# Moving the token work of a fused vision kernel to other slots of its timetable

## The chip, the cores and the metric

The kernel runs on one core of one Trainium2 chip. The metric is the time of one execution on the device in microseconds. The engines are TensorE (PE in the profile; PEld is its weight load), VectorE (DVE), ScalarE (ACT), GpSimd (POOL) and SyncE (SP, the queue from which plain DMAs are issued).

## The reference

The input is 64 images of 64x64 pixels with 3 channels. Three parts follow one another:

```python
h = layer_norm(x @ fc0_w + fc0_b)               # 32 channels per pixel
for i in range(4):                              # the tower: four spectral layers
    h = spectral_conv(h, w1, w2) + conv(h)      # 2-D Fourier transform, 24x12 modes mixed, back
    h = layer_norm(h)
    if i < 3: h = gelu(h)
h = fc3(gelu(fc2(gelu(fc1(h)))))                # one value per pixel
h = layernorm(h + attention(h))                 # a row of 64 values is one token
h = layernorm(h + ffn(h))                       # product-key memory, see below
```

After the tower an image is 64 tokens of width 64, 4096 tokens in all. The last part (`ffn`) finds for each token and each of 8 heads the 16 best of 4096 key pairs (a top-16 over each of two lists of 64 keys, A and B, then a top-16, C, over 50 sums of them), takes a softmax of the 16 scores, gathers 16 rows of 128 floats (key and value) from a table in HBM, sums them with these weights, and runs a causal attention of 8 heads over the tokens of each image.

## The kernel before

**Tower.** The images are worked in 8 groups of 8. Each group passes five stages. Stages 0 to 3 have 16 steps of 512 pixels (convolution and inverse transform, layer norm, gelu, transpose; `STEP_SLOTS`, lines 378 to 390 for TensorE), 9 drains in which the same pipeline empties, and then the mode phases "f3", "mix", "ts", "hi" and "t3" (lines 403 to 462): small matmuls that fill PSUM banks by turns, emptied by ScalarE (even ones, lines 568 to 587) and VectorE (odd ones, lines 712 to 723). The mixing part is "mix": six chunks (line 425), four copies from each bank (lines 572 and 716). A phase starts when both engines have emptied the phase before it. The last stage has the three dense layers (`fc1_step`, `fc2_step`, `fc3_step`). The 38 slots of each of stages 0 to 3 and the 26 of the last make 178 slots per group.

**Token work.** 128 tokens make a tile: 4 tiles a group, 32 in all. Its events are issued from `slot()`, which every engine calls at the same places of its own program, so that the order on each engine is the order of the slots: tower work of the slot, then the events that the table has put there. For each tile there are events before the gather (PRE: "hT" to "sub", then "pick0eq" to "pick2sum", which make the row numbers; "expw" and "norm" make the weights), the gather, scaling and summing of 8 heads, and the events after it (POST: "h1Tq" to "store"). `hin` (line 1075) asks SyncE's queue for the 128 tokens that "hT" transposes. Top-16 is `top16` (lines 1249, 1251, 1253: max, find, drop).

**Gathers.** GpSimd is not in the table: it issues 16 indirect DMAs a head (line 1094), in the order of the heads, as soon as the tile's row numbers are there (`s_idx`, line 1335) and one of the two row buffers (`GB = 2`) is free, that is when the head before last has been summed (`s_ws`, line 1358). "scale" (line 1204) is done on ScalarE in four parts a head, four rows each, and waits for the DMAs of its part; "fold" (line 1348) and "sum" (lines 1354 and 1358) are VectorE's and halve 16 rows to one.

**The timetable.** `tile_events` (line 884) gives every event of a tile a due time, in units in which a tile takes one and a group four. `slot_ends` (line 902) says when, on the same scale, each slot ends, from a weight for each sort of slot. Two such scales exist: `TIME` for scaling, folds and sums and `ROOM` for all other events. `timetable` (line 918) puts each event into the first slot that ends after its due time, not before the event ahead of it in its chain, with at most three non-sum events a slot and TensorE's jobs (`JOBS`) in slots of their own. The orders of group 0, group 1, all later groups and the tail (`ORDER_0`, `ORDER_1`, `ORDER_G`, `ORDER_T`) are cut from that table. In group 0 there is no token work; in the tail, after the last tower stage, the rest of the token work runs with no tower work between. Scaling of a tile starts nearly two tiles after its `hin`.

Of the kernel before, what the change touches and what calls it, by code (L numbers as in the profile page):

```python
# [813 lines left out]
def lay_out(a):  # L814
# [17 lines left out]
    for g in range(2):  # L832
# [18 lines left out]
TILES = 4  # L851
HEADS, NK, TOPK, DIM = 8, 64, 16, 64
# [12 lines left out]
PARTS = 4  # L865
# [3 lines left out]
PRE = (["hT", "qkv", "att", "ctx", "res1", "ln1", "h1T", "qpk", "sim0"] + ["A" + x for x in TOP] + ["sim1"]  # L869
       + ["B" + x for x in TOP] + ["best", "index"] + ["C" + x for x in TOP] + ["sub"]  # L870
       + ["pick%d%s" % (n, x) for n in range(3) for x in ("eq", "mul", "sum")])
JOBS = ["hT", "qkv", "att", "ctx", "res1", "h1T", "qpk", "sim0", "sim1",
        "h1Tq", "qT", "kT", "s0", "s1", "pT0", "o0", "pT1", "o1", "oT", "res2"]
POST = [("h1Tq", 1.9), ("qT", 2.0), ("kT", 2.2), ("s0", 2.3), ("s1", 2.4), ("expa", 2.65), ("pT0", 2.69),
        ("o0", 2.73), ("pT1", 2.77), ("o1", 2.81), ("oT", 2.85), ("res2", 2.88), ("ln2", 2.91), ("store", 2.97)]
LINKS = {"ln1": 11, "best": 2, "index": 1, "sub": 1, "norm": 2, "o0": 1, "o1": 1, "ln2": 11}


def links(kind):

    return 1 if kind[0] in "ABC" or kind[0:4] == "pick" else LINKS.get(kind, 0)


def tile_events(tile):


    start, end = 0.04, 0.88
    events = [(start - 0.03, "hin")]
    events += [(start + (end - start) * n / len(PRE), kind) for n, kind in enumerate(PRE)]
    events += [(0.69, "expw"), (0.73, "norm")]  # L890
    for u in range(HEADS):
        for p in range(PARTS):
            events.append((0.97 + (u + (p + 1) / PARTS) / HEADS, "scale%d%d" % (u, p)))
        events += [(0.99 + (u + 1) / HEADS, "fold%d" % u), (1.0 + (u + 1) / HEADS, "sum%d" % u)]
    events += [(at, kind) for kind, at in POST]
    return [((tile + TILES) * UNIT + round(at * UNIT), kind, tile) for at, kind in events]


EVENTS = sorted((e for tile in range(GROUPS * TILES) for e in tile_events(tile)), key=lambda e: e[0])


def slot_ends(per_step, per_drain, rsqrt, modes, last):


    steps = [rsqrt if i % 4 == 3 else per_step for i in range(STEPS)] + [per_drain] * LAG_W
    modes = [modes[name] for name in MODE_SLOTS for _ in MODE_SLOTS[name]]
    final = [last[0]] * LAG_T2 + [last[1]] * (STEPS - LAG_T2) + [last[2]] * (LAG_T2 + 3)
    ends = np.cumsum((steps + modes) * LAYERS + final)
    return [round(x) for x in ends / ends[-1] * TILES * UNIT]


TIME = slot_ends(3.5, 2.5, 3.5, {"f3": 3.0, "mix": 4.0, "ts": 5.0, "hi": 4.0, "t3": 4.0}, (3.0, 5.6, 3.5))
ROOM = slot_ends(1.0, 2.0, 0.2, {"f3": 0.7, "mix": 3.5, "ts": 0.5, "hi": 0.7, "t3": 0.7}, (1.0, 1.5, 2.0))
SLOTS = len(TIME)
JOB_SLOTS = ([True] * STEP_SLOTS + [False] * sum(len(at) for at in MODE_SLOTS.values())) * LAYERS + [True] * LAST_SLOTS


def timetable():
# [3 lines left out]
    for at, kind, tile in EVENTS:  # L922
        sums = kind[0:4] in ("fold", "scal") or kind[0:3] == "sum"
        g, part = divmod(at, TILES * UNIT)
        ends = TIME if sums else ROOM
        s = min(g, GROUPS) * SLOTS + (next(n for n, end in enumerate(ends) if part < end) if g < GROUPS else 0)
# [25 lines left out]
def slot_order(g):  # L952


    slots, jobs, count = [[] for _ in range(SLOTS)], 0, 0
    for s, at, kind, tile in TABLE:
        if s // SLOTS == g:
            slots[s % SLOTS].append((kind, tile - TILES * g, jobs))
            jobs += kind in JOBS
            count += links(kind)  # L960
    return slots, jobs, count
# [472 lines left out]
```

How the kernel before makes its waits and increments, by code:

```python
        def layer_norm(g, st):  # L163
            sp.wait_ge(s_h, g * (STAGES * STEPS) + st * STEPS)
            sp.nop(nofuse=True)
            sp.dma_start(lnc[:, :], d["ln"][bass.ds(st * P, P), 0:2]).then_inc(s_ln, 16)
# [1 line left out]
        def conv_bias(g, st):  # L169
            sp.wait_ge(s_h, g * (STAGES * STEPS) + st * STEPS + 1)
            sp.nop(nofuse=True)
            sp.dma_start(dcc[:, :], d["ln"][bass.ds(st * P, 32), :]).then_inc(s_dcc, 16)
# [5 lines left out]
        def mixed(g, st, n):  # L179
            sp.wait_ge(s_bF, g * B_GROUP + st * B_FWD + B_MIX + n + 1)
            sp.nop(nofuse=True)
# [1 line left out]
        def store_rows(g, n):  # L184
            sp.wait_ge(s_o3, g * PAIRS + n + 1)
            sp.nop(nofuse=True)
            for i in (2 * n, 2 * n + 1):
                q, r = i // 8, i % 8
                for k in range(4):
                    dst = hs[bass.ds(g * 8 + 4 * q + k, 1), 8 * (r // 2) * P:8 * (r // 2 + 1) * P]
                    dst = dst.rearrange("p (j f x) -> p f j x", f=2, x=P)[:, r % 2]
                    row = 64 * (i % 2) + 32 * (k // 2) + k % 2
                    src = o3[row:row + 1, (n % 2) * BANK:(n % 2 + 1) * BANK]
                    sp.dma_start(dst, src.rearrange("p (j x) -> p j x", x=P)).then_inc(s_out[n % 2], 16)
# [1 line left out]
        def tower(g, slots, ahead=True):  # L196
# [22 lines left out]
                if n % 8 == 1 and n > 8 and ahead:  # L219
                    q = n // 8 - 1
                    sp.wait_ge(s_fc1, g * (PAIRS * 8) + 32 * (q + 1))
                    sp.nop(nofuse=True)
```

## Time and profile before

| | us |
|---|---|
| runs of the kernel | 6726.67, 6715.39, 6725.14 |
| median | 6725.14 |
| the profiled execution | 6705.22 |
| its span | 6703.4 |
| mean granted TensorE clock in it | 0.782 |

The profile is of one execution. Its page gives for each engine the busy time and the share of the span, and digits for 40 equal slices of it (9 is 90% busy or more). A view by windows gives, for a stretch of the span, its length, then each engine's busy time with the number of instructions, the clock granted to TensorE as a share of 2.4 GHz, the share of time that the DMA engines moved data, and GB/s. The columns in that order are: us, PE, PEld, DVE, ACT, POOL, PEclk, DMA share, GB/s. Stages begin with the first square of step 0 (line 494), mode phases with the first matmul of line 407, mixing parts with the first matmul of line 425 and end with the first of line 437.

### The profile page before, as it was taken

What the parts mean: (1) busy time and instruction counts of PE and PEld (TensorE: products, weight loads), DVE (VectorE), ACT (ScalarE), POOL (GpSimd) and SP (SyncE); (2) the same over time, 40 slices, a digit from 0 to 9 for tenths busy, and PEclk for the clock granted to TensorE, in tenths of its full rate; (3) what the DMA queues carried; (4) which work ended last, traced back from release to release, by engine and by line L of the source; (5) the groups of instructions that cost most, each with busy time, mean ns of one, the idle gap of its engine ahead of it and who ended that gap; (6) DMA issues with size and microseconds to landing.
All of it is one profiled execution on the core that took longest, in us unless ns stands there. A gap on an engine that the chain in (4) does not pass through costs nothing.

```text
span 6703.4 us, 135996 instructions
## 1 busy us (share of the span) xinstructions
PE 4853.9 (72%) x44522; PEld 3797.2 (57%) x44522; DVE 4538.7 (68%) x14790; ACT 4032.3 (60%) x9688; POOL 4097.4 (61%) x4100
## 2 busy tenths in 40 slices
PE   8888787887777787788878787788778877711111
PEld 7865666476645676376655676377655766311111
DVE  5555777687767767688767867688776777744441
ACT  5555566766666666766667666766657666733322
POOL 0000576676666776576766776577766766577775
PEclk9898788888887788878888888878788877955555
DMA  1000122122212222122212222122212222112211
GB/s 41 23 15 19 51 64 60 51 63 60 59 53 63 62 63 60 51 61 60 64 51 56 69 62 60 44 68 62 62 52 53 70 61 59 40 53 52 52 52 42
DMA packets 182079, 362.72 MB, mean 54 GB/s; under 512 B 88000, under 2 KB 90048, under 8 KB 181184
## 3 DMA queue, kind: packets, MB, share of 16 engines
q0 software_dynamic: 131072, 268.70, 15.3%
q1 hardware_dynamic: 50256, 84.79, 4.1%
q8 instruction: 376, 6.16, 0.4%
q14 instruction: 375, 3.07, 0.2%
HBM read 351.10 MB, written 2.10 MB: 53 GB/s over the span
## 4 chain that ended last, share of the span: by engine, by line
PE 32%; DVE 27%; issue 14%; POOL 14%; ACT 9%; SPq 1%; DMA 1%; DVEq 1%; ACTq 0%; POOLq 0%
POOL ffn L1094 14%; PE psum L437 4%; PE psum L447 3%; DVE ffn L1251 3%; PE psum L312 3%; PE psum L407 3%; DVE dk L716 2%; PE psum L283 2%; ACT ffn L1204 2%; PE psum L296 2%; DVE pl L662 2%; PE psum L275 2%; DVE ffn L1249 2%; PE psum L284 2%; PE psum L425 2%
## 5 line engine op out<-in xcount | busy, mean ns | idle before, releaser
L1094 POOL DMA_INDIRECT ffn<-in_kv,ffn x4096 | 4097.2, 1000 | 2569.9 <-issue 1941.3
L1204 ACT ACTIVATE ffn<-ffn 128x128 f32<-128x128 f32 x4096 | 1299.6, 393 | 689.1 <-DMA ffn<-in_kv,ffn 686.4
L623 DVE TENSOR_REDUCE ssq<-sq 128x16 f32<-128x512 f32 x640 | 437.1, 683 | 439.2 <-ACT yz L497 411.9
L494 ACT ACTIVATE sq<-psum 128x512 f32<-128x512 f32 x640 | 379.9, 594 | 480.7 <-PE psum L284 270.1
L283 PEld LDWEIGHTS psum<-wconv,h 128*128 128x128 f32 x4096 | 551.5, 207 | 153.2 <-issue 88.7
L283 PE MATMUL psum<-wconv,h 128*128 128x128 f32 x4096 | 606.4, 295 | 29.3 <-ACT yz L497 28.1
L296 PEld LDWEIGHTS psum<-cst,yz 128*128 128x128 f32 x2560 | 311.7, 151 | 518.0 <-DVE yz L654 252.6
L1348 DVE TENSOR_TENSOR ffn<-ffn 128x1024 f32<-128x1024 f32 x256 | 313.0, 1223 | 420.6 <-ACT ffn L1204 406.5
L296 PE MATMUL psum<-cst,yz 128*128 128x128 f32 x2560 | 438.7, 298 | 214.3 <-DVE yz L654 154.4
L425 PE MATMUL psum<-xg,wm 32*64 32x32 f32 x18432 | 485.5, 273 | 135.4 <-DVE dk L716 62.8
L312 PE MATMUL psum<-cst,pl 128*128 128x96 f32 x4096 | 560.5, 284 | 14.3 <-DVE pl L662 14.3
L425 PEld LDWEIGHTS psum<-xg,wm 32*64 32x64 f32 x18432 | 466.6, 200 | 161.5 <-issue 158.5
L284 PE MATMUL psum<-xg,cst 96*128 96x512 f32 x1024 | 550.2, 620 | 0.0
L312 PEld LDWEIGHTS psum<-cst,pl 128*128 128x128 f32 x4096 | 529.9, 203 | 19.0 <-issue 12.4
L572 ACT ACTIVATE dk<-psum 32x192 f32<-32x192 f32 x768 | 372.0, 484 | 172.6 <-PE psum L425 157.5
L716 DVE COPY dk<-psum 32x192 f32<-32x192 f32 x768 | 366.6, 477 | 142.2 <-PE psum L425 114.7
L654 DVE TENSOR_TENSOR yz<-yz,rs 128x512 f32<-128x512 f32 x640 | 437.4, 683 | 2.2
L662 DVE COPY pl<-psum 128x512 f32<-128x512 f32 x512 | 349.4, 685 | 123.5 <-PE psum L312 120.5
L504 ACT ACTIVATE h<-psum,lnc 128x512 f32<-128x512 f32 x512 | 398.2, 778 | 43.5 <-PE psum L296 40.4
L497 ACT ACTIVATE yz<-psum 128x512 f32<-128x512 f32 x640 | 379.3, 593 | 0.0
L437 PE MATMUL psum<-cst,dk 128*96 128x64 f32 x1536 | 253.7, 368 | 160.8 <-DVE dk L716 100.5
L1186 ACT ACTIVATE ffn<-psum 128x512 f32<-128x512 f32 (+1 forms) x352 | 167.3, 475 | 335.8 <-DVE ffn L1282 147.6
(145 smaller groups left out, 8905.8 us busy)
## 6 DMA issues: line engine op xcount, KB each, us to landing
wm<-in_modes SPq DMA_DIRECT2D x192, 384.0 KB
ffn<-in_kv,ffn POOLq DMA_INDIRECT x4096
tower<-pl SPq DMA_DIRECT2D x512, 2.0 KB
h<-in_x SPq DMA_DIRECT2D x64, 48.0 KB
ffn<-in_consts SPq DMA_DIRECT2D x1, 1497.0 KB, 7.8
ffn<-tower SPq DMA_DIRECT2D x32, 32.0 KB
out<-ffn SPq DMA_DIRECT2D x32, 32.0 KB
cst<-in_consts SPq DMA_DIRECT2D x1, 818.0 KB, 4.4
```

Source lines behind the costliest of these rows:

```text
L283: mm(y[:, j * P:(j + 1) * P], blk, w, start=(j == 0), stop=False, skip_group_check=True)
L284: last = mm(y, fwi[0:96, (r % 2) * P:(r % 2 + 1) * P], gi[0:96, at:at + BANK], start=False, stop=True, skip_group_check=True)
L296: last = nc.tensor.transpose(t_bank[:, j * P:(j + 1) * P], z[:, j * P:(j + 1) * P], ident)
L312: last = mm(a_bank[at % 2][:, j * 96:(j + 1) * 96], p[:, j * P:(j + 1) * P], fw, start=True, stop=True)
L425: last.append(mm(out, wm[rows, w0:w0 + 64], xs[rows, x0:x0 + 32], start=True, stop=True))
L437: last = mm(out[0:96, m * 64:(m + 1) * 64], m2[:, at:at + 96], cbd2, start=True, stop=True)
L623: V.tensor_reduce(ssq[:, b * 64 + (i % 4) * 16:b * 64 + (i % 4 + 1) * 16], sq[:, (i % 2) * BANK:(i % 2 + 1) * BANK].rearrange("p (a c) -> ...
L654: V.tensor_tensor(z, z, r, ALU.mult).then_inc(s_z, 1)
L662: V.tensor_copy(pl[:, (i % 2) * BANK:(i % 2 + 1) * BANK], b_bank[i % 2]).then_inc(s_bD, 1)
L716: last = V.tensor_copy(mix_dst(m2, n, part), mix_src(src, part))
L1094: self.nc.gpsimd.indirect_dma_start(out=self.gb[:, at:at + 128], out_offset=None, in_=self.d["kv"], in_offset=bass.IndirectOffsetOnAxis(ap ...
L1204: last = A(row, row, ACT.Identity, scale=self.wt[:, n * TOPK + k:n * TOPK + k + 1])
```

## The change

The due times of a tile's events and the weights of the two scales are changed. Each tile of a group is moved back by 0.104 units more than the one before it, so that the four tiles start at the same place of stages 0 to 3 (the last stage takes the remaining time). The events before the gather get spacings by a table of paces in place of equal ones, "expw" and "norm" follow "sub", and the heads' events are spaced by 0.94. The scale `TIME` gives drains a weight of 0.5 in place of 2.5 and mode slots up to 8 in place of 5. No event is added or dropped, and no instruction is changed.

```diff
+TOP_PACE = {"max0": 2.0, "find0": 2.5, "drop0": 2.5, "max1": 2.0, "find1": 2.8}
+PACE = {"ln1": 3.5, "best": 3.0, "index": 4.5, "sub": 0.8}
+
+
+def pace(kind):
+
+    if kind[0] in "ABC":
+        return TOP_PACE[kind[1:]]
+    return 2.2 if kind[0:4] == "pick" else PACE.get(kind, 1.2)
+
...
 def tile_events(tile):
 
 
-    start, end = 0.04, 0.88
+    back = 0.104 * (tile % TILES)
+    start, end = 0.08 - back, 0.92 - back
     events = [(start - 0.03, "hin")]
-    events += [(start + (end - start) * n / len(PRE), kind) for n, kind in enumerate(PRE)]
-    events += [(0.69, "expw"), (0.73, "norm")]
+    at, step = start, (end - start) / sum(pace(kind) for kind in PRE)
+    for kind in PRE:
+        events.append((at, kind))
+        at += step * pace(kind)
+        if kind == "sub":
+            events += [(at + 0.04, "expw"), (at + 0.08, "norm")]
     for u in range(HEADS):
         for p in range(PARTS):
-            events.append((0.97 + (u + (p + 1) / PARTS) / HEADS, "scale%d%d" % (u, p)))
-        events += [(0.99 + (u + 1) / HEADS, "fold%d" % u), (1.0 + (u + 1) / HEADS, "sum%d" % u)]
-    events += [(at, kind) for kind, at in POST]
+            events.append((0.98 - back / 2 + 0.94 * (u + (p + 1) / PARTS) / HEADS, "scale%d%d" % (u, p)))
+        events += [(1.0 - back / 2 + 0.94 * (u + 1) / HEADS, "fold%d" % u), (1.01 - back / 2 + 0.94 * (u + 1) / HEADS, "sum%d" % u)]
+    events += [(at - back, kind) for kind, at in POST]
     return [((tile + TILES) * UNIT + round(at * UNIT), kind, tile) for at, kind in events]
...
-TIME = slot_ends(3.5, 2.5, 3.5, {"f3": 3.0, "mix": 4.0, "ts": 5.0, "hi": 4.0, "t3": 4.0}, (3.0, 5.6, 3.5))
-ROOM = slot_ends(1.0, 2.0, 0.2, {"f3": 0.7, "mix": 3.5, "ts": 0.5, "hi": 0.7, "t3": 0.7}, (1.0, 1.5, 2.0))
+TIME = slot_ends(3.0, 0.5, 3.0, {"f3": 3.0, "mix": 6.0, "ts": 8.0, "hi": 6.0, "t3": 6.0}, (3.0, 5.6, 3.5))
+ROOM = slot_ends(0.6, 1.3, 0.1, {"f3": 0.7, "mix": 4.0, "ts": 0.7, "hi": 0.7, "t3": 0.7}, (0.6, 0.7, 1.2))
```

## Rows read from the trace of the kernel before

**Rows 1.** The page: busy time and instructions of each engine; POOL in 40 slices of the span.

```profile
PE 4853.9 (72%) x44522; PEld 3797.2 (57%) x44522; DVE 4538.7 (68%) x14790; ACT 4032.3 (60%) x9688; POOL 4097.4 (61%) x4100
...
POOL 0000576676666776576766776577766766577775
```

**Rows 2.** Busy time by stretch: stage 0 and last stage of group 0; stage 0 of group 1.

```profile
18.10:81.00 62.90, 59.70 (x401) 55.17 (x400) 40.79 (x96) 37.55 (x70) 0.00 (x0) 1.00 0.06 20
81.00:127.80 46.80, 40.34 (x740) 37.66 (x741) 20.44 (x37) 20.54 (x40) 0.00 (x0) 0.71 0.10 27
455.20:567.50 112.30, 98.09 (x544) 38.79 (x545) 48.80 (x104) 75.63 (x128) 0.00 (x0) 1.00 0.02 4
567.50:649.70 82.20, 71.65 (x430) 63.38 (x429) 55.91 (x224) 40.45 (x78) 0.00 (x0) 0.74 0.06 18
```

**Rows 3.** The same of group 6: steps with drains, then modes, stage by stage; last stage.

```profile
4343.60:4431.60 88.00, 76.79 (x459) 67.81 (x459) 69.38 (x245) 59.01 (x145) 66.39 (x68) 0.75 0.25 68
4431.60:4497.90 66.30, 47.81 (x759) 44.54 (x760) 51.20 (x169) 38.94 (x103) 42.54 (x40) 0.63 0.21 59
4497.90:4578.10 80.20, 70.72 (x495) 58.41 (x494) 62.59 (x184) 60.24 (x147) 61.30 (x63) 0.98 0.24 67
4578.10:4643.80 65.70, 47.18 (x758) 43.09 (x758) 49.70 (x234) 38.57 (x103) 43.48 (x45) 0.64 0.24 66
4643.80:4728.90 85.10, 70.48 (x482) 58.34 (x480) 70.05 (x148) 57.89 (x140) 60.97 (x57) 0.92 0.21 59
4728.90:4783.90 55.00, 47.42 (x756) 43.48 (x757) 28.09 (x59) 34.71 (x88) 42.09 (x43) 0.66 0.28 75
4783.90:4894.60 110.70, 81.03 (x499) 65.70 (x497) 97.59 (x369) 66.82 (x162) 67.33 (x68) 0.83 0.19 52
4894.60:4947.50 52.90, 45.66 (x751) 41.01 (x750) 26.65 (x49) 34.58 (x88) 40.10 (x43) 0.68 0.28 76
4947.50:5108.00 160.50, 121.84 (x619) 53.27 (x619) 110.11 (x395) 112.17 (x243) 91.08 (x92) 0.91 0.16 41
```

**Rows 4.** The same of the mixing parts: group 0, stage 0; group 6, stages 0 to 3.

```profile
87.60:105.30 17.70, 13.71 (x577) 13.39 (x578) 11.49 (x24) 12.03 (x26) 0.00 (x0) 0.60 0.25 70
...
4440.70:4471.70 31.00, 15.92 (x581) 15.12 (x581) 27.32 (x123) 23.53 (x65) 15.41 (x17) 0.54 0.26 74
4585.00:4620.20 35.20, 19.53 (x589) 17.98 (x589) 31.83 (x176) 18.86 (x47) 22.58 (x24) 0.52 0.29 81
4735.80:4758.60 22.80, 17.52 (x579) 16.37 (x579) 16.60 (x42) 17.23 (x43) 17.48 (x18) 0.52 0.39 106
4901.50:4922.80 21.30, 16.85 (x584) 15.71 (x584) 14.09 (x28) 18.79 (x49) 16.29 (x17) 0.55 0.39 110
```

**Rows 5.** Groups of VectorE instructions: busy us, mean ns of one, idle before, releaser.

```profile
L716 DVE COPY dk<-psum 32x192 f32<-32x192 f32 x768 | 366.6, 477 | 142.2 <-PE psum L425 114.7 <-issue 9.1 <-DVE ffn L1253 3.2
...
L1348 DVE TENSOR_TENSOR ffn<-ffn 128x1024 f32<-128x1024 f32 x256 | 313.0, 1223 | 420.6 <-ACT ffn L1204 406.5 <-DVE ffn L1249 3.2 <-DVE ffn L1251 2.1
L1251 DVE FIND_INDEX8 ffn<-ffn 128x8 uint32<-128x64 f32 x1024 | 202.0, 219 | 0.5
...
L1249 DVE MAX8 ffn<-ffn 128x8 f32<-128x64 f32 x1024 | 141.4, 210 | 28.1 <-ACT ffn L1186 26.6
L1327 DVE TENSOR_TENSOR ffn<-ffn 128x1600 f32<-128x1600 f32 x64 | 116.3, 1817 | 0.0
...
L1354 DVE TENSOR_TENSOR ffn<-ffn 128x512 f32<-128x512 f32 (+1 forms) x512 | 285.5, 558 | 19.7 <-DVE ffn L1305 1.1 <-DVE ffn L1249 1.1
L1358 DVE TENSOR_TENSOR ffn<-ffn 128x128 f32<-128x128 f32 x256 | 76.4, 298 | 8.8
```

**Rows 6.** Waits in group 6, 4343.6 to 4431.6 us: us in total, times, longest.

```profile
PE psum L1120 <- DMA ffn<-tower: 4.1, 1, 4.1
```

**Rows 7.** Timeline of POOL: first gather of tile 27, last gather of tile 31.

```profile
5853.97 0.94 POOL L1094 DMA_INDIRECT ffn<-in_kv,ffn  x1 [10.12 <-DVE ffn L1335]
...
6666.53 0.94 POOL L1094 DMA_INDIRECT ffn<-in_kv,ffn  x1 [0.30 <-issue]
```

## The prediction

> **What bounds the kernel now.** I read the page first: no engine is busy for more than 72% of the span, and POOL, which starts late, works on in its last slices [rows 1]. There are two regimes: the tower with token work laid into its slots, and a tail of token work alone.
>
> The tower regime I read by stretches. A stage without token work takes 62.9 us for its steps and drains and 46.8 us for its mode phases; the last stage takes 112.3 us [rows 2]. In the steps and drains TensorE is busy 95% of the time; in the mode phases nothing is: VectorE and ScalarE work 20 us each of 46.8. In a settled group (4343.6 to 5108.0 us, 764.4 us) each stage stands in two rows, steps with drains, then modes [rows 3]. Token work adds 25.1, 17.3, 22.2 and 47.8 us to the four stretches of steps and drains, 19.5, 18.9, 8.2 and 6.1 us to the modes, 48.2 us to the last stage. VectorE carries 565.4 us of this group, 271.8 us more than the tower alone (4 x 61.2 + 48.8): two tiles' top-16 and pick work falls into stage 3's steps and into the last stage, while the modes of stages 2 and 3 have VectorE idle half the time.
>
> How a mode phase answers to VectorE work is seen in its mixing part, the first seven slots of it: 17.7 us bare, 31.0, 35.2, 22.8 and 21.3 us in stages 0 to 3 [rows 4]. In stage 1 VectorE is busy 31.8 of 35.2 us, so there it is the bound.
>
> The tail is bound by the gathers: POOL issues one every 1.25 us (0.94 busy, 0.30 between), 16 a head, 20.0 us a head. The first gather of tile 27 comes at 5854.0 us, the last of tile 31 at 6666.5 us [rows 7]: 40 heads, then 36 us to the end of the span at 6703.4.
>
> **The change, part by part.** No instruction is added or removed; the two tables place the same events in other slots. I worked out both slot orders by hand from the functions. A group's 128 scaling parts before lie 46 in steps, 19 in drains, 42 in modes, 21 in the last stage; after 38, 4, 63 and 23. Pre work (top-16, best, index, picks) of one tile now fills each stage's last drains and its modes; POST work goes mostly to the start of the next stage or, for two tiles, its modes.
>
> *Modes.* After the change the mixing part holds, in the slots that VectorE must finish before its last copy, in stage 0: five find or drop rounds (8 x 0.21 = 1.7 us), three max rounds (141.4 us for 1024 of them, so 8 x 0.14 = 1.1), best and index (about 3.1), two folds (1.2) and two sums (2 x 0.56 + 0.30 = 1.4), and 2.3 of small ones: 22.4 us [rows 5]. Six drains of four copies take 12 us (of 0.48 each, back to back) [rows 5]. The same count for stage 1 of before gives 20.6 + 12 = 32.6 against 35.2 measured [rows 4], so I add 2.6 for start and gaps: 37 us in stage 0, and by the same count 37, 38 and 39.5 in stages 1 to 3. There a fold stands right behind its own scaling in the first of these slots and waits on ScalarE: 1 to 2 us more. The rest of the modes takes 29.1 us bare and 30.5 to 35.3 now; the slots behind the last "ts" and first "hi" drain now hold 9 to 12 us of picks, fold and sum where at most 6 stood, so I take 35 to 37. Sum 72, 73, 76, 78 = 299 us against 239.9: **+59 us a group**. Bounds: +40 (all of the rest stays at today's 31 us, no waits) to +75.
>
> *Steps and drains.* Counted by the operations in the slots, stage 3 loses some 34 us of VectorE work (of 97.6 - 40.8 = 57), stages 0 and 2 some 8, stage 1 one; ScalarE loses 8 us in stage 3, 3 in stage 0, none in stage 2, 10 in stage 1. What a microsecond taken out is worth: the first stage of group 1, with one tile's pre work and no scalings, takes 82.2 us with 13.5 us less VectorE and 18.6 us less ScalarE work than the 88.0 us of its like in group 6 [rows 2, 3]: 0.2 us each, since TensorE bounds. Stage 3 is bound by VectorE (97.6 of 110.7), so there it is nearly whole until TensorE takes over. In stage 0 TensorE also waits 4.1 us for the hidden rows that were asked for only two slots before [rows 6]; they are now asked for in slot 5 and used in slot 8, which hides it. Against that, VectorE enters each stage with pick and sum work of the last mode slots (some 4 us). I take 80, 75, 82 and 87 against 88.0, 80.2, 85.1, 110.7: **-40 us a group**. In the 82 and the 87 I count 3 and 5 us for gathers: 16 parts in the modes ask for 80 us of gathers in a phase of 76, and the two row buffers let POOL be at most two heads (40 us) ahead; walked head by head the first parts of the next stage come late by that much. Bounds: -24 (only stage 3 gives) to -62 (drains fall to 25 us).
>
> *Last stage.* VectorE's token work falls from 61 us (110.1 - 48.8) to about 20 by its slots, ScalarE's from 36.5 (112.2 - 75.6) to about 32.5. ScalarE then does 108 us. The bare 112.3 plus 0.85 of the 32.5 is 140; I take 141: **-19.5 us**, bounds -12 to -28.
>
> Sum: +59 - 40 - 19.5 = -0.5 a group, times seven groups with token work: **-4 us**.
>
> *Tail.* The table of after has tile 27's first two heads and a part of the second's scalings inside the last group; only 38 heads are left, but POOL starts the 38 some 3 us later against the tower's end: -37 us. New: in the tail the last pick of tile 28 stands behind tile 27's last sum. POOL, done with tile 27, waits for scaling, fold, norm and sum and for five picks of 1.8 us: fold and sum 2.6, picks 9.1 [rows 5], some 4 for the last landing, its scaling and the norm: +16 us, once. A projection moved ahead of the last sum: -2. **-23 us**, bounds -40 to -10.
>
> Total -27 us. The profiled execution took 6705.2 us (span 6703.4) and would take 6678; the median of the runs shown, 6725.1, lies 20 us above it, so I forecast 6698 us. About 0.2% (13 us) is what a measurement can tell from no change.
>
> *The clock.* The mixing parts run at a granted clock of 0.52 to 0.55, the bare one at 0.60 [rows 4]; the modes at 0.63 to 0.68, and steps and drains at 0.92 to 0.98 in stages 1 and 2, 0.83 in stage 3 and 0.75 in stage 0, behind the last stage [rows 3]. With levels of 1.2 and 2.4 GHz, 0.75 is half the time at either. Stage 0's TensorE busy time is 76.8 against 70.7 us. I carry no loss for it, since stages 1 and 2 come out of today's modes at full clock. The Trainium skill ("TensorE: Matmul & The Clock Gate", Part 1) says that the throttled state is the default and activity releases it; modes stretched by VectorE would by that make every stage start slow. The trace has it in stage 0 only.
>
> **The rivals.**
> 1. *The steps give little back (slower).* Modes grow as worked out, but outside stage 3 TensorE and its chained jobs hold the steps and drains where they are. For it: 0.2 us per us in stage 0, and 82.2 us with hardly any scalings [rows 2]. Against: stage 2's VectorE is busy 70.1 of 85.1 us [rows 3]. Price: 16 us x 7 = +112: 6810 us. It decides from a give-back of less than 36 us a group, where modes, last stage and tail cancel it.
> 2. *The drains come down nearly to bare.* With 4 scaling parts in drains instead of 19, ScalarE stops delaying the small copies that TensorE waits for, and the drains fall to 25 us. For it: bare steps and drains are 62.9 us. Against: the layer norm and its transpose now stand at the drains' start in every stage. Another -18 x 7 = -126: 6572 us.
> 3. *The clock.* Every stage starts as stage 0 does: 6.1 us x 3 stages x 7 = +128: 6826 us. It is the page's rule at work; against it stand the clocks of stages 1 and 2 [rows 3].
> 4. *Nothing moves but labels*: VectorE's work is the same 271.8 us, and slots stretch with what is in them; within 13 us of before, 6725 us.
>
> **How the numbers follow.** My forecast's sum holds with 0.43: of that 0.26 faster, 0.09 same, 0.08 slower, as its own range (6650 to 6745) lies across the line. Rival 1: 0.22; rival 2: 0.21; rival 3: 0.09; rival 4: 0.05. Faster 0.26 + 0.21 = 0.47; same 0.14; slower 0.39. The forecast stays on the faster side mainly by the tail, which hangs on counts alone. The range reaches to rivals 1 and 2 but not wholly to 3 and to the sum of all best bounds: 6585 to 6815 us.
>
> **What would show it.** In the windows of a settled group: modes of 72 to 78 us with VectorE busy over 60 (now 28 to 51); mixing parts of 37 to 41 us; steps and drains of 75 to 87 us and none above 95; a last stage near 141 us; the wait for the hidden rows gone; tile 27's gathers begun some 50 us before the tower's end; one wait of POOL of some 16 us for tile 28's indices. If modes stay under 66 us, my chain on VectorE is wrong; if steps and drains sum above 330 us, rival 1 has it; a granted clock under 0.8 in the steps of stages 1 to 3 would be rival 3.

## The result, and the profile after

The changed kernel takes 7035.79 us (median of 4 runs, 7024.64 to 7051.21) against 6723.95 us (6715.39 to 6726.67): ratio 1.0466, 95% interval 1.0447 to 1.0485. It is slower by 312 us; forecast were 6698 us and a range to 6815. The profiled execution has a span of 7022.5 us, 319 us more than before.

The page shows how little an average tells here: hardly any engine's busy time moves (TensorE's rises by 88.5 us, at a mean granted clock of 0.759 instead of 0.782), all shares fall a little. In the chain that ended last, POOL's gather line holds the largest single share, 24%; before it had 14%.

```profile
PE 4942.4 (70%) x44522; PEld 3921.1 (56%) x44522; DVE 4547.9 (65%) x14790; ACT 4012.8 (57%) x9660; POOL 4120.3 (59%) x4100
...
POOL 0000666756666566756666566755667566677776
...
PE 38%; POOL 24%; DVE 15%; issue 14%; ACT 8%; DMA 1%; DVEq 0%; ACTq 0%; POOLq 0%; SPq 0%
POOL ffn L1110 24%; PE psum L312 5%; PE psum L283 4%; PE psum L296 4%; PE psum L284 4%; PE psum L303 3%; PE psum L275 2%; PE psum L407 2%; PE psum L425 2%; PE psum L344 2%; DVE dk L716 2%; ACT ffn L1220 2%; DVE ffn L1267 2%; PE psum L437 2%; DVE ffn L1265 1%
```

Lines of the token work stand 16 further down in the changed file: the gather of L1094 is L1110, the scaling of L1204 is L1220, the last sum of L1358 is L1374, the row numbers of L1335 come from L1351.

Group 6 of the changed kernel by stretches, in the columns and the order of [rows 3]:

```profile
4573.50:4660.40 86.90, 77.61 (x448) 70.05 (x446) 61.77 (x192) 52.73 (x125) 56.46 (x58) 0.72 0.22 61
4660.40:4733.90 73.50, 47.45 (x759) 43.71 (x758) 58.48 (x219) 44.74 (x121) 38.65 (x37) 0.63 0.19 52
4733.90:4824.40 90.50, 78.99 (x509) 66.10 (x508) 62.77 (x207) 49.34 (x105) 46.09 (x48) 0.89 0.18 50
4824.40:4899.50 75.10, 48.35 (x763) 44.12 (x762) 58.79 (x220) 45.88 (x124) 46.24 (x44) 0.64 0.20 54
4899.50:4994.40 94.90, 76.97 (x483) 64.48 (x482) 65.25 (x209) 55.92 (x129) 67.39 (x69) 0.89 0.23 63
4994.40:5073.10 78.70, 48.32 (x773) 43.63 (x771) 62.70 (x224) 44.98 (x124) 45.67 (x42) 0.67 0.19 51
5073.10:5165.40 92.30, 78.15 (x491) 65.05 (x491) 60.80 (x181) 56.46 (x132) 69.65 (x71) 0.87 0.24 65
5165.40:5247.70 82.30, 49.91 (x763) 45.70 (x762) 65.37 (x251) 44.66 (x123) 45.06 (x42) 0.63 0.18 49
5247.70:5381.10 133.40, 109.29 (x588) 46.93 (x589) 70.63 (x150) 105.07 (x228) 102.01 (x104) 0.93 0.21 55
sum 807.60, PE 615.04 PEld 489.78 DVE 566.55 ACT 499.77 POOL 517.22; mean PE 68.34 PEld 54.42 DVE 62.95 ACT 55.53 POOL 57.47
```

Against [rows 3] the modes take 309.6 us instead of 239.9 (+69.7), steps and drains 364.6 instead of 364.0 (+0.6), the last stage 133.4 instead of 160.5 (-27.1): the group is 43.2 us longer. Stage 3's steps and drains lost 36.8 us of VectorE work (97.6 to 60.8) and got 18.4 us shorter; stages 1 and 2, whose VectorE work stayed or fell by 4.8 us, got 10.3 and 9.8 us *longer*. That is what has to be explained.

What POOL waits for in the same group says where to look: first before (4343.6 to 5108.0 us), then after (us in total, times, longest):

```profile
POOL ffn L1094 <- issue: 152.7, 498, 1.3
POOL ffn L1094 <- DVE ffn L1358: 66.6, 12, 17.6
POOL ffn L1094 <- DVE ffn L1335: 30.1, 3, 12.9
```

```profile
POOL ffn L1110 <- issue: 152.4, 500, 0.3
POOL ffn L1110 <- DVE ffn L1374: 123.0, 10, 27.3
POOL ffn L1110 <- DVE ffn L1351: 15.3, 1, 15.3
```

POOL does nothing but gathers. Its 517.2 us of busy time, 152.4 between gathers and 138.3 of waits are the group's 807.6 us; before, 515.3 (the POOL column of [rows 3]), 152.7 and 96.7 are its 764.4, to 0.3 us. So 512 gathers need some 670 us of POOL in a group, and no group of these kernels can be shorter: a group is 670 us and whatever POOL stands. Of the 43.2 us, 41.6 are more standing; waits for a free row buffer (the last sum of the head before last) grew by 56.4 us, those for row numbers fell by 14.8. This is bookkeeping and not yet a cause: POOL would also stand longer in a group that something else had made longer. The timeline of POOL shows where it stands; the three longest waits for a sum in this group (start, us, what it waited for):

```profile
4813.53 0.94 POOL L1110 DMA_INDIRECT ffn<-in_kv,ffn  x1 [0.30 <-issue]
4840.15 0.94 POOL L1110 DMA_INDIRECT ffn<-in_kv,ffn  x1 [25.68 <-DVE ffn L1374]
...
4986.67 0.94 POOL L1110 DMA_INDIRECT ffn<-in_kv,ffn  x1 [0.30 <-issue]
5014.94 0.94 POOL L1110 DMA_INDIRECT ffn<-in_kv,ffn  x1 [27.32 <-DVE ffn L1374]
...
5163.15 0.94 POOL L1110 DMA_INDIRECT ffn<-in_kv,ffn  x1 [0.30 <-issue]
5182.90 0.94 POOL L1110 DMA_INDIRECT ffn<-in_kv,ffn  x1 [18.82 <-DVE ffn L1374]
```

Each of these gaps begins near the end of a stage's drains (4786.3 to 4824.4, 4957.9 to 4994.4, 5134.9 to 5165.4 us) and ends inside the mixing part, with the first sum of the modes. They are 71.8 of the 123.0 us. In the drains and "f3" of stages 1 to 3 the new table has no sum at all (the table before has one or two in every stage): POOL fills both buffers there, which takes it up to 40 us, and then stands until the mixing part has worked off a head. The Trainium skill ("Perfetto Trace Analysis", Optimization Strategy) reads a gap that repeats on the engine that should be saturated as a possible lack of room for the next tile. The trace agrees as to the buffers (25.7, 27.3, 18.8 us, each released by the sum), though POOL's 59% is not the highest busy share of the page, since the 0.30 us between two gathers is not counted in it.

### The profile page after: what moved, and what is told of

It is laid out like the page before. It is cut to its first block, busy times and chain, and to the rows that moved or that the text cites. A ratio compares the mean times of both kernels' runs of the same rounds, so it can differ in the third digit from the quotient of the medians.

```text
span 7022.5 us, 135942 instructions
## 1 busy us (share of the span) xinstructions
PE 4942.4 (70%) x44522; PEld 3921.1 (56%) x44522; DVE 4547.9 (65%) x14790; ACT 4012.8 (57%) x9660; POOL 4120.3 (59%) x4100
## 4 chain that ended last, share of the span: by engine, by line
PE 38%; POOL 24%; DVE 15%; issue 14%; ACT 8%; DMA 1%; DVEq 0%; ACTq 0%; POOLq 0%; SPq 0%
POOL ffn L1110 24%; PE psum L312 5%; PE psum L283 4%; PE psum L296 4%; PE psum L284 4%; PE psum L303 3%; PE psum L275 2%; PE psum L407 2%; PE psum L425 2%; PE psum L344 2%; DVE dk L716 2%; ACT ffn L1220 2%; DVE ffn L1267 2%; PE psum L437 2%; DVE ffn L1265 1%
## 5 line engine op out<-in xcount | busy, mean ns | idle before, releaser
L1110 POOL DMA_INDIRECT ffn<-in_kv,ffn x4096 | 4120.1, 1006 | 2866.0 <-issue 1945.0
L1220 ACT ACTIVATE ffn<-ffn 128x128 f32<-128x128 f32 x4096 | 1288.9, 391 | 764.5 <-DMA ffn<-in_kv,ffn 760.8
L283 PE MATMUL psum<-wconv,h 128*128 128x128 f32 x4096 | 623.1, 300 | 143.5 <-ACT yz L497 143.4
L312 PE MATMUL psum<-cst,pl 128*128 128x96 f32 x4096 | 601.3, 296 | 62.0 <-DVE pl L662 62.0
L425 PE MATMUL psum<-xg,wm 32*64 32x32 f32 x18432 | 463.8, 269 | 217.7 <-DVE dk L716 150.9
L312 PEld LDWEIGHTS psum<-cst,pl 128*128 128x128 f32 x4096 | 568.8, 215 | 70.3 <-issue 54.1
L425 PEld LDWEIGHTS psum<-xg,wm 32*64 32x64 f32 x18432 | 446.8, 195 | 242.7 <-issue 242.5
L284 PE MATMUL psum<-xg,cst 96*128 96x512 f32 x1024 | 570.2, 640 | 0.0
L437 PEld LDWEIGHTS psum<-cst,dk 128*96 128x96 f32 x1536 | 248.2, 279 | 316.7 <-issue 307.7
```

The costliest lines, as they stand in the source:

```text
L283: mm(y[:, j * P:(j + 1) * P], blk, w, start=(j == 0), stop=False, skip_group_check=True)
L284: last = mm(y, fwi[0:96, (r % 2) * P:(r % 2 + 1) * P], gi[0:96, at:at + BANK], start=False, stop=True, skip_group_check=True)
L312: last = mm(a_bank[at % 2][:, j * 96:(j + 1) * 96], p[:, j * P:(j + 1) * P], fw, start=True, stop=True)
L425: last.append(mm(out, wm[rows, w0:w0 + 64], xs[rows, x0:x0 + 32], start=True, stop=True))
L437: last = mm(out[0:96, m * 64:(m + 1) * 64], m2[:, at:at + 96], cbd2, start=True, stop=True)
L1110: self.nc.gpsimd.indirect_dma_start(out=self.gb[:, at:at + 128], out_offset=None, in_=self.d["kv"], in_offset=bass.IndirectOffsetOnAxis(ap ...
```

## The experiments

**Theory G**, formed on the view above: the timetable bunches the heads (scaling, fold, sum) in the modes, POOL, with no head worked off in the drains, ends up before two full buffers, and the gathers missed there pace the modes, the next steps and the last stage. **Rival W** (the expectations call it theory M): the VectorE work in the modes and what of it reaches into the steps is the loss, whatever POOL does. **Rival C**: TensorE's clock, lowered by longer modes or by one wait in the drains.

**1, 2. The scale `TIME` alone, both ways.** In the changed kernel the scale of before; in the kernel before the new scale.

```diff
 # the changed kernel
-TIME = slot_ends(3.0, 0.5, 3.0, {"f3": 3.0, "mix": 6.0, "ts": 8.0, "hi": 6.0, "t3": 6.0}, (3.0, 5.6, 3.5))
+TIME = slot_ends(3.5, 2.5, 3.5, {"f3": 3.0, "mix": 4.0, "ts": 5.0, "hi": 4.0, "t3": 4.0}, (3.0, 5.6, 3.5))
```

> The changed kernel with the scale TIME as before, so that scalings, folds and sums go back into the drains (4 to 5 parts a drain instead of 1, 9 to 12 in the modes instead of 15 or 16); pre and post work stay where the change put them. Theory M (VectorE fills the modes with top-16 and picks, and the steps give nothing back because TensorE holds them): the sums are a small part of VectorE's work, so the time stays within 1% of the changed kernel, 6970 to 7050 us. Theory G (gathers are bunched: 16 parts per mode phase ask POOL for 80 us, and POOL idles in the drains because both row buffers are full): most of the loss goes, under 6850 us, and POOL's idle stretches in the drains disappear.

> The kernel before with only the scale TIME of the change: 15 or 16 scaling parts in every mode phase and 1 in every drain, pre and post work as before. Theory G: nearly the whole loss appears, 6950 us or more. Theory M: little changes, 6700 to 6800 us.

With the old scale the changed kernel takes 6697.12 us (ratio to before 0.9961, 0.9943 to 0.9978): the whole loss is gone, and it is a little faster than before. POOL still waits 66.4 us of its group 6 for sums, as much as before (66.6), but never for more than 8.5 us. With the new scale alone the kernel before takes 7095.11 us (1.0574, 1.0554 to 1.0594). Both came out as theory G had them. So the scale of the heads is the cause, and moving the work before and after the gather is not; that part fills the modes too (285.8 us in group 6 of the first of these kernels, 309.6 in the changed one, 239.9 before), without a loss.

**3, 4. A quarter of the gathers.** Only every fourth of a head's 16 rows is gathered (three of four gathers are left out; scaling, folds and sums run over all rows as they stand in the buffer), in the changed kernel and in the one before. POOL is then busy 13.2 of 81.5 us in stage 0's steps and drains, where the changed kernel has 56.5 of 86.9, so it should hold nothing up.

```diff
+        V.memset(ffn.gb, 0.0)
...
-            for k in range(TOPK):
+            for k in range(0, TOPK, 4):
...
-            act.wait_ge(self.s_gath[u % GB][p], t * (HEADS // GB * 64) + 64 * (u // GB + 1))
+            act.wait_ge(self.s_gath[u % GB][p], t * (HEADS // GB * 16) + 16 * (u // GB + 1))
```

> The changed kernel with a quarter of the gathers: each scaling part waits for one gather of its four rows, the other three are left out, so that POOL needs 5 us a head instead of 20. Only the body counts (from the start to the end of the last tower stage, 6191.5 us in the changed kernel), since the tail is bound by gathers anyway. Theory G: the end of the tower comes down to that of the kernel before with the same cut, or below. Theory M: it stays at 6100 us or more.

> The kernel before with the same quarter of the gathers. Its tower ended at 5863.0 us. Both theories: a little earlier, 5750 to 5860 us, as ScalarE waits for gathers some 12 us a group. The difference between this and the changed kernel with the same cut is the loss that is not due to gathers: Theory G says under 80 us, Theory M over 250 us.

The whole times are 6362.36 and 6284.72 us, but here the tail, bound by gathers, shrinks too, so I read where the tower ends, by its last VectorE instruction (L675). In this order: the changed kernel, the changed one with a quarter, before, before with a quarter:

```profile
6190.77 0.75 DVE L675 TENSOR_SCALAR pl<-psum,cst 128x512 f32<-128x512 f32 x1 [5.71 <-PE psum L356]
```

```profile
5907.43 0.75 DVE L675 TENSOR_SCALAR pl<-psum,cst 128x512 f32<-128x512 f32 x1 [4.84 <-PE psum L356]
```

```profile
5862.28 0.75 DVE L675 TENSOR_SCALAR pl<-psum,cst 128x512 f32<-128x512 f32 x1 [1.71 <-PE psum L356]
```

```profile
5842.51 0.75 DVE L675 TENSOR_SCALAR pl<-psum,cst 128x512 f32<-128x512 f32 x1 [1.75 <-PE psum L356]
```

Taking the pressure of the gathers away shortens the tower of before by 19.8 us and that of the changed kernel by 283.3. Of its 328.5 us of loss, 263.6 are due to gathers; 64.9 remain without them. So the changed kernel's tower does not come down to that of before, as the first text had it, but the rest is under the 80 us of the second.

Where the gathers cost is seen in group 6 of the changed kernel with a quarter of them, steps with drains of stages 0 to 3:

```profile
4371.90:4453.40 81.50, 72.72 (x446) 65.63 (x446) 60.93 (x192) 52.74 (x125) 13.22 (x14) 0.77 0.10 30
4527.40:4617.70 90.30, 79.06 (x507) 66.03 (x507) 62.33 (x206) 49.30 (x105) 11.32 (x12) 0.89 0.08 24
4692.70:4781.30 88.60, 74.49 (x481) 62.28 (x482) 64.30 (x209) 55.58 (x129) 15.71 (x16) 0.90 0.09 27
4858.40:4935.40 77.00, 71.70 (x506) 59.62 (x504) 61.42 (x184) 56.10 (x131) 17.38 (x16) 0.98 0.11 31
```

Against the changed kernel's 86.9, 90.5, 94.9 and 92.3 us the gathers cost 5.4, 0.2, 6.3 and 15.3 us here, and 6.5 in the last stage (133.4 to 126.9). Stage 1 is the exception: its 90 us are not due to gathers at all. In both kernels TensorE waits 4.0 to 4.1 us for ln1 in its drains (last section).

**5. The remaining 65 us.** The changed kernel with the scale of before (experiment 1), a quarter of the gathers.

> The kernel with the new due times and the scale TIME of before, with only every fourth row gathered (three of four gathers left out, as in the two kernels with a quarter of the gathers). Those two ended the tower at 5843 us (timetable of before) and 5908 us (changed). If the 65 us that remain without the gathers' pressure come from the new scale TIME (scalings, folds and sums in the modes), the tower ends here at 5830 to 5850 us; if they come from the work before the gather, which fills the modes in this kernel too, at 5890 to 5910 us.

Its tower ends at 5813.4 us, earlier than both (6253.59 us in all, 0.931). So without gather pressure the new scale costs 94.8 us (5908.2 - 5813.4) and the moved work before and after the gather *gains* 29.9 (5843.3 - 5813.4). It went the first way, but 17 us below its range: I had not expected a gain from the moved work. The new scale's cost then lies in the modes: in group 6 307.0 against 286.8 us, with 337.4 against 349.3 in steps and drains; over the seven groups with token work 137.9 us more in the modes and 34.3 less in steps and drains. Rival W is thus a part: work moved onto VectorE in the modes is not all given back. With all gathers the old scale ends the tower at 5864.9 us, no earlier than before: there the gathers cost 51.5 us (5864.9 - 5813.4) against 19.8 before, which takes the gain away.

**6, 7. Which weight of the scale.** The changed kernel with the drains' weight put back, and with the mode slots' weights put back. In the recorded texts theory A is POOL's standing in the drains, theory B a lack of gathers for the many heads in the modes, and rival C is what is called rival W here.

```diff
 # 6, 7
-TIME = slot_ends(3.0, 0.5, 3.0, {"f3": 3.0, "mix": 6.0, "ts": 8.0, "hi": 6.0, "t3": 6.0}, (3.0, 5.6, 3.5))
+TIME = slot_ends(3.0, 2.5, 3.0, {"f3": 3.0, "mix": 6.0, "ts": 8.0, "hi": 6.0, "t3": 6.0}, (3.0, 5.6, 3.5))
...
+TIME = slot_ends(3.0, 0.5, 3.0, {"f3": 3.0, "mix": 4.0, "ts": 5.0, "hi": 4.0, "t3": 4.0}, (3.0, 5.6, 3.5))
```

> The changed kernel with one number of TIME restored: the weight of drain slots 2.5 instead of 0.5; the weights of the mode slots stay at 6 and 8. Per settled group the scaling parts then lie 18 in the drains (4 after, 19 before), 57 in the modes, 33 in the steps, 20 in the last stage. Theory A (the loss comes from GpSimd standing with both row buffers full in drains that use no head): most of the loss goes, 6760 to 6830 us. Theory B (the loss comes from more heads in the modes than GpSimd can serve there, 15 parts a phase ask for 75 us): little goes, 6930 to 7010 us. Rival C (VectorE's folds and sums in the modes, as work, no matter what GpSimd does) gives the same as B, with modes of 75 us or more.

> The changed kernel with the other numbers of TIME restored: mode slots 4 and 5 as before, drains left at 0.5. Scaling parts per settled group: 4 in the drains, 52 in the modes (63 after), 45 in the steps, 27 in the last stage. Theory A (empty drains): most of the loss stays, 6920 to 7010 us, and the last stage, with 27 parts, takes 135 us or more. Theory B or C (crowded modes): modes shorten to 71 us on average and the time falls to 6780 to 6860 us.

With heads in the drains again: 6746.46 us (1.0038, 1.0018 to 1.0059), 14 us better than Theory A's best. With fewer heads in the modes and the drains left empty: 7018.17 us (1.0451, 1.0433 to 1.0468), 8 us beyond Theory A's worst, with a last stage of 142.8 us. Restoring one number, the drains' 0.5, takes back 289 of the 312 us; restoring the modes' weights takes back 18. Since a scale is made of shares, the first also takes 6 of 63 scaling parts out of the modes and 5 of 38 out of the steps. The group with that number restored has modes as long as the changed kernel's (311.1 against 309.6 us), but 335.4 us of steps and drains instead of 364.6, and 124.4 us of last stage instead of 133.4. What POOL waits for in it (4384.3 to 5155.2 us):

```profile
POOL ffn L1110 <- issue: 152.5, 496, 1.6
POOL ffn L1110 <- DVE ffn L1374: 73.5, 15, 19.3
POOL ffn L1110 <- DVE ffn L1351: 25.5, 1, 25.5
```

The steps of stages 2 and 3 (without their drains) show how POOL's standing is paid a stage later. First the changed kernel, then this one, then the changed one with a quarter of the gathers (columns as in [rows 3]):

```profile
4899.50:4957.90 58.40, 48.70 (x294) 38.63 (x294) 42.47 (x101) 38.74 (x93) 44.69 (x46) 0.91 0.26 73
5073.10:5134.90 61.80, 50.71 (x282) 39.62 (x283) 38.10 (x84) 38.78 (x95) 47.17 (x49) 0.83 0.25 70
```

```profile
4704.70:4754.50 49.80, 45.36 (x279) 35.77 (x280) 39.93 (x96) 35.74 (x86) 38.11 (x39) 0.91 0.26 77
4871.20:4917.20 46.00, 44.17 (x296) 34.50 (x295) 39.37 (x87) 37.61 (x89) 35.69 (x34) 1.00 0.25 75
```

```profile
4692.70:4745.10 52.40, 46.66 (x292) 36.66 (x293) 41.55 (x101) 38.36 (x92) 11.94 (x12) 0.93 0.14 40
4858.40:4906.20 47.80, 45.48 (x296) 35.84 (x295) 39.15 (x87) 38.50 (x93) 12.84 (x12) 0.96 0.14 42
```

TensorE, VectorE and ScalarE have nearly the same work in all three. In the first, POOL works without a pause (44.7 us busy and 13.7 between gathers are all of the 58.4) and issues 46 and 49 gathers, where the second issues 39 and 34; with a quarter of them the same slots take 52.4 and 47.8 us. In stage 3's steps ScalarE's wait for gathered rows is 14.7 us in the changed kernel and 0.2 in this one:

```profile
ACT ffn L1220 <- DMA ffn<-in_kv,ffn: 14.7, 5, 3.9
```

```profile
ACT ffn L1220 <- DMA ffn<-in_kv,ffn: 0.2, 1, 0.2
```

In stage 2's steps this wait is 7.7 against 7.3 us and does not show the 8.6 us between the two; the quarter's 52.4 us put 6.0 of them down to gathers. In the changed kernel's last stage POOL does not pause either (102.0 busy and 31.7 between, of 133.4); with a quarter of the gathers that stage takes 126.9.

**8. One step further.** Steps and drains 3.5, mode slots 3.5 and 4, on the changed kernel's due times.

```diff
+TIME = slot_ends(3.5, 3.5, 3.5, {"f3": 3.0, "mix": 3.5, "ts": 4.0, "hi": 3.5, "t3": 3.5}, (3.0, 5.6, 3.5))
```

> The kernel with the scale TIME of before (6697 us) taken one step further in the same direction: slots of steps and drains weigh 3.5 each, mode slots 3.5 and 4, so that 26 scaling parts lie in the drains, 38 in the modes, 42 in the steps, 22 in the last stage. If time follows how evenly the heads are spread (theory A and B alike), 6670 to 6700 us, since the spread is a little more even than the 17, 45, 44, 22 of that kernel; if the drains are the wrong place because TensorE waits there for ScalarE (what the change was made to avoid), 6720 to 6780 us with drains of 38 us or more.

6696.51 us (0.9966, 0.9953 to 0.9978), within the first expectation and level with experiment 1. POOL waits 51.1 us for sums in group 6, but 42.6 once for row numbers: 93.7 us in all, hardly less than the 96.7 before, and the group is 761.0 us against 764.4. These two kernels beat both of the comparison; in the profiled executions their gain is the tail (830.5 and 830.1 us from tower end to span end, 840.4 before), since their towers end 2 us later than before.

**9, 10. Does the clock cost?** Two dummy 128x512 matmuls into a spare bank behind each mixing chunk keep TensorE busy in the modes; in the changed kernel and in that of experiment 1.

```diff
                 last[3].then_inc(full1, 1)
+                for _ in range(2):
+                    mm(t_bank, ident, cst[:, 0:512], start=True, stop=True)
```

> The changed kernel with two matmuls of 128x512 added behind each of the six mixing chunks, into a PSUM bank that is free there; nobody reads them. They take some 2 to 3.5 us per chunk of idle TensorE time (a mixing slot lasts 6.3 us, TensorE is busy 2.5 of it). If the clock lost in the VectorE-bound mixing part costs time behind it (the ts and hi parts and the next steps run partly at 1.2 GHz), the granted clock of the modes rises from 0.63 to over 0.8 and a group gets 10 to 25 us shorter (6850 to 6970 us). If it costs nothing, the time stays at 7036 or grows.

> The added matmuls of the mixing parts on the kernel with the old scale for scalings, folds and sums (6697 us). If the clock counts: 6550 to 6650 us. If not: 6697 or more, as TensorE has the more to do.

The granted clock rises (0.77 instead of 0.63 in stage 0's modes, 0.809 instead of 0.759 over the span), the time hardly: 7007.34 us (1.0429, 1.0407 to 1.045), some 28 us better than the changed kernel, and 6693.06 us (0.9965, 0.995 to 0.9979) against 6697.12. Neither text was met: the modes' clock stayed under 0.8, and the times lie between what was given for a clock that counts and one that does not. The traces show where the gain is. Group 0, which has no token work, gets 16.6 us shorter in the changed kernel (554.4 to 537.8) and 11.1 in the other; the seven groups with token work, which carry 323.5 us of the tower's loss, change by -5.6 and +5.7 us. As far as the modes' clock goes, rival C is not the cause. Stage 0's modes with the dummies, against the second row of the group above:

```profile
4642.30:4715.80 73.50, 56.65 (x782) 44.47 (x782) 58.56 (x219) 44.80 (x121) 38.58 (x37) 0.77 0.19 51
```

The same 73.5 us at a faster clock: TensorE does not set them.

**11, 12. The wait for the layer norm in the drains.** In the changed kernel TensorE waits 4.12 us for ln1's last operation in stage 1's drains, and its matmuls run at half speed behind it (last section). A longer pace for ln1 takes that wait away; in the changed kernel and in that of experiment 1.

```diff
-PACE = {"ln1": 3.5, "best": 3.0, "index": 4.5, "sub": 0.8}
+PACE = {"ln1": 8.0, "best": 3.0, "index": 4.5, "sub": 0.8}
```

> The changed kernel with one pace altered (8.0 instead of 3.5 behind the layer norm ln1): its transpose h1T stands three or four slots behind ln1 instead of one or two, all else within a slot or two of where it was. In the changed kernel TensorE waits 4.1 us for ln1 in the drains of stages 0 to 2 and then runs some 10 us at half clock. If this is what keeps the drains at 36 to 38 us, they fall to 30 to 32 in stages 0 to 2, stage 3 (where h1T already stood two slots behind) stays at 30, and the whole gains 100 to 130 us: 6905 to 6935. Against it: if the drains are long because of VectorE's work, they stay, and the time is 7020 to 7050.

> The same room behind ln1, on the kernel with the old scale for scalings, folds and sums (which took 6697 us). The wait there was 2.4 us and the drains 33 to 39 us. If the wait costs time directly and through the clock: 6640 to 6680 us; if not, 6697 again.

7016.56 us (1.045, 1.0433 to 1.0468) and 6738.07 us (1.0027, 1.0016 to 1.0038): 19 us better and 41 us worse than the kernels they change. Both expectations missed. The wait fell from 4.12 to 0.46 us and the four drains of group 6 from 141.2 to 126.7 us as hoped, but the changed kernel's steps grew from 223.4 to 230.9 and its modes from 309.6 to 315.0. That steps grow when drains shrink fits a group set by POOL's standing, but no run tests it. In experiment 12 the seven groups with token work lose 52.1 us in steps and drains, as hoped, and gain 86.3 in the modes (34.1 in all); what makes the modes longer was not taken apart.

## Why the prediction was wrong, step by step

All sizes are of group 6. Over the seven groups with token work the tower lost 323.5 us, 46.2 a group.

- **Modes**: +59 us a group forecast, +69.7 measured, within the bounds of +40 to +75. The mixing parts came as counted, 37, 37, 38 and 39.5 plus 1 to 2 us for a fold that waits for its scaling:

```profile
4667.20:4704.00 36.80, 17.22 (x588) 16.33 (x588) 33.68 (x177) 28.45 (x81) 18.17 (x18) 0.54 0.23 66
4831.30:4869.80 38.50, 17.74 (x588) 16.74 (x588) 33.73 (x177) 27.27 (x77) 22.86 (x23) 0.53 0.25 71
5001.20:5040.30 39.10, 15.96 (x589) 14.96 (x589) 34.61 (x177) 24.00 (x61) 19.57 (x20) 0.58 0.24 65
5173.80:5215.50 41.70, 18.32 (x588) 17.35 (x589) 35.22 (x182) 24.19 (x61) 19.57 (x20) 0.51 0.22 61
```

  VectorE is busy 34 to 35 us of them. The rest of the modes took 36.7, 36.6, 39.6 and 40.6 us where I took 35 to 37.
- **Steps and drains**: this step failed. Forecast -40 us a group with bounds of -24 to -62; measured +0.6, outside them. In the working it was the sentence that allowed 3 and 5 us for gathers. I saw that 16 parts in the modes ask for 80 us of gathers in a phase of 76, and that two buffers let POOL be two heads ahead; I looked only at the supply inside the modes. What I left out is the other side: with 4 scaling parts in the drains and, outside stage 0, no sum, POOL runs up against its two buffers, *stands* until the mixing part, and does not make that up, since it needs 670 us of a group that I wanted at 764. Experiment 6 isolates the drains' weight: with the drains' weight restored, and modes still as long as the changed kernel's, steps and drains give 28.6 us, which lies inside my bounds. With a quarter of the gathers the changed kernel's stretches take 337.4 us instead of 364.6, so 27.2 of the missed 40.6 us are the gathers'. The other 13.4 are a second miss, in what emptied drains give back: 90.3 us in stage 1 where I had 75, against 10 us too many that I had for stage 3. From the last convolution matmul of a stage (lines 283, 284; 275 in stage 0) to its first mode matmul, the drains of the seven groups took 970.0 us against 950.6 before, and with a quarter of the gathers 949.3 against 919.4: taking 15 of 19 scaling parts out of them, and putting other token work in, shortened nothing in sum.
- **Last stage**: -19.5 forecast, -27.1 measured, inside -12 to -28. In experiment 6 it is -36.1 (124.4 us, with 20 scaling parts instead of 23).
- **Sum of a group**: -0.5 forecast, +43.2 measured. Of the difference of 43.7, steps and drains are +40.6, modes +10.7, the last stage -7.6. The tower ends 328.5 us later, 5.0 of them in group 0.
- **Tail**: -23 us forecast, -9.4 measured (831.0 against 840.4), just outside the bounds of -40 to -10. The stall for tile 28's row numbers came at its price, 16.66 us against 16; but tile 27's third head started at 6196.4 us, 4.9 us behind the tower's end, where my count (38 heads left, 3 us later than the 9.0 us ahead of it before) had it some 6 us ahead. These 11 us of POOL's lateness are most of the 13.6 that the tail missed.

```profile
6315.75 0.94 POOL L1110 DMA_INDIRECT ffn<-in_kv,ffn  x1 [0.30 <-issue]
6333.35 0.94 POOL L1110 DMA_INDIRECT ffn<-in_kv,ffn  x1 [16.66 <-DVE ffn L1351]
```

- **The wait for the hidden rows** [rows 6] is gone, as forecast; stage 0's steps and drains took 86.9 us all the same, where I had 80; with a quarter of the gathers they take 81.5.
- **The rivals**: rival 1 (the steps give little back, 6810 us) had the direction and the stretch, and its condition, a give-back of less than 36 us, was met; its reason (TensorE and its chained jobs hold the steps) was the one in stage 1 only, where TensorE's wait for ln1 and the 90 us stay with a quarter of the gathers too; and its floor, nothing but stage 3 gives, was not low enough, since stages 1 and 2 became slower. Rival 2 fell: drains took 30 to 38 us. Rival 3's sign was there (0.72 in stage 0's steps and drains instead of 0.75, 0.89 in stages 1 and 2 instead of 0.98 and 0.92), but never under the 0.8 that I had named for the steps of stages 1 to 3, and experiments 9 and 10 price the modes' clock at 28 us and less, most of it in group 0.
- **The range** ended at 6815 us, at rival 1's price. My own worst bounds together, +75 - 24 - 12 = +39 us a group and -10 for the tail, would have reached 6725 + 7 x 39 - 10 = 6988 us, and the measured time lies beyond that too, since nothing in the working let a stretch of steps get slower than before. A count of POOL's time per group, 512 x (1.00 + 0.30) = 666 of 764 us, could be had from the page and the POOL row of the tail: only 98 us of standing were free, and 36 slots of drains a group were about to hold 4 of 128 scaling parts.

## What to carry to other kernels

Before moving consumers of a buffered stream into some phases, add up what the producer needs over the whole period. Here it was needed for 88% of it (gaps between its instructions counted), and a phase without consumers that outlasted two buffers made it stand for time that was not made up. How evenly they lie mattered less: 17 and 26 scaling parts in the drains gave the same time (6697.1 and 6696.5 us), 4 gave 7035.8. More row buffers, the other way to feed POOL through such a phase, were not tried. Price an emptied phase by the producer's standing in it, and look for the cost in the phases behind it, which seem to have lost work and yet get longer. Ask also what the emptied phase gives back when the producer cannot hold it up: the drains here gave nothing. When work leaves a phase that has room for it, ask who was fed there.

## What the runs showed of the hardware

Behind a wait of 4.12 us in stage 1's drains TensorE runs at half its speed: groups of four 128x128 matmuls take 1.06 us instead of 0.60, for some 9 us (timeline of PE, changed kernel).

```profile
4792.34 0.60 PE L296 MATMUL psum<-cst,yz 128*128 128x128 f32 x4
...
4798.37 0.39 PE L1148 MATMUL psum<-cst,ffn 128*64 128x128 f32 x1 [4.12 <-DVE ffn L1254]
4798.56 1.06 PE L296 MATMUL psum<-cst,yz 128*128 128x128 f32 x4
4799.41 1.06 PE L303 MATMUL psum<-cst,h 128*128 128x128 f32 x4
...
4808.64 0.60 PE L303 MATMUL psum<-cst,h 128*128 128x128 f32 x4
```

That is the level of 1.2 GHz instead of 2.4: the granted clock is 0.54 from 4798.6 to 4807.0 us and 1.00 from 4808.2 on. In the kernel before, the like wait took 1.73 us, and the matmuls behind it ran as those ahead of it:

```profile
4565.93 0.27 PE L1132 MATMUL psum<-cst,ffn 128*64 128x128 f32 x1 [1.73 <-DVE ffn L1238]
4566.15 0.63 PE L296 MATMUL psum<-cst,yz 128*128 128x128 f32 x4
```

The Trainium skill ("TensorE: Matmul & The Clock Gate", Part 1) has the throttled state as the default that activity releases, and this stretch agrees. With it stage 1's drains take 38.1 us (38.3 with a quarter of the gathers), without it 31.7 (experiment 11), and in the kernel before 30.0. As a term of the sum it came to little, as experiments 9 to 12 show.

The same stretch of one kernel can vary by the clock alone. In group 6 of experiment 1's kernel stage 0's steps and drains take 100.1 us at 0.65, with as many matmuls as the 86.9 at 0.72 of the changed kernel; in its groups 2 to 5 and 7 they take 89.3 to 92.1. In group 6 the granted clock is 0.50 for the first 45 us of the stretch, in group 4 for the first 30. Both groups run the same order of events, so those 8 us are no effect of the timetable; why the clock stays low longer is open.
